# Head-then-tap logits, 32 handed rows, two more absolute sums on ScalarE and a new order in a pre-norm dynamic-convolution and ternary-FFN kernel

**Profiler page.** How to read it: one execution, slowest core, us unless ns; L and a number is a source line. 1 busy time by engine, 2 the same in 40 slices (tenths; PEclk the granted TensorE clock), 3 DMA queues, 4 the chain that set the end, 5 groups by cost and what they waited for, 6 DMA issues and landing times.

```text
span 189.3 us, 4517 instructions; the slowest of 8 cores (183.3 to 189.3 us)
## 1 busy us (share of the span) xinstructions
PE 139.8 (74%) x1410; PEld 83.1 (44%) x1410; DVE 137.6 (73%) x229; ACT 125.2 (66%) x134; POOL 107.0 (57%) x159
## 2 busy tenths in 40 slices
PE   0000287508385759998879799999999999999991
PEld 0000142204253545564546466566567566665440
DVE  2123456887968999979877998998889996676441
ACT  0460458558687886697985798497979888765420
POOL 7500403232544266869866488628489899966640
PEclk9999999975559966999999999999999999999999
DMA  5959999965456548338458679657441525322243
GB/s 121 226 187 361 301 294 287 334 236 140 167 122 176 177 98 227 120 84 265 105 136 283 189 238 287 212 165 254 121 150 55 197 66 202 99 114 111 111 185 152
DMA packets 14506, 34.81 MB, mean 184 GB/s; under 512 B 2610, under 2 KB 5170, under 8 KB 13970
## 3 DMA queue, kind: packets, MB, share of 16 engines
q1 hardware_dynamic: 14482, 34.52, 59.0%
HBM read 19.46 MB, written 10.98 MB: 161 GB/s over the span
## 4 chain that ended last, share of the span: by engine, by line
PE 46%; DMA 17%; ACT 9%; issue 9%; DVE 6%; SPq 5%; POOLq 4%; POOL 2%; DVEq 0%; ACTq 0%
PE ps_ff L620 23%; DMA xs<-x 13%; PE ps_wp L569 8%; PE ps_bt L581 6%; PE ps_pa L597 3%; PE ps_t L557 3%; ACT xn L467 3%; PE ps_t L607 3%; DMA stage<-wn 3%; POOLq L282 2%; ACT xnT L474 2%; POOLq L284 2%; DMA bn<-stage 2%; ACT wtern L526 2%; ACT bts L489 2%
## 5 line engine op out<-in xcount | busy, mean ns | idle before, releaser
L620 PE MATMUL ps_ff<-wtern,xn2T 128*128 128x512 bf16 x256 | 59.7, 379 | 1.5 <-ACT xn2T L502 1.4
L316 POOL TENSOR_TENSOR xs<-xs,biasb 128x1024 f32<-128x1024 f32 x16 | 37.8, 2365 | 12.8 <-ACT xn L495 12.8
L569 PE MATMUL ps_wp<-wlb,xnT 128*128 128x496 bf16 x128 | 37.0, 443 | 5.6 <-ACT xnT L474 5.6
L557 PE MATMUL ps_t<-ident,xn 128*128 128x128 bf16 x128 | 12.0, 248 | 32.9 <-ACT xn L467 32.9
L489 ACT COPY bts<-ps_bt 128x1024 bf16<-128x1024 bf16 x32 | 32.2, 1008 | 4.7 <-PE ps_bt L581 4.7
L620 PEld LDWEIGHTS ps_ff<-wtern,xn2T 128*128 128x128 bf16 x256 | 23.9, 98 | 25.9 <-issue 1.8
L403 DVE TENSOR_TENSOR xs<-ps_ff,xs 128x512 f32<-128x512 f32 x32 | 21.7, 683 | 13.7 <-PE ps_ff L620 13.7
L467 ACT ACTIVATE xn<-xs,nm,rs 128x1024 bf16<-128x1024 f32 x16 | 19.9, 1242 | 17.8 <-POOL nm L285 17.6
L306 POOL TENSOR_TENSOR wn<-ex,recs 128x496 bf16<-128x496 f32 x16 | 19.9, 1241 | 12.6 <-DVE recs L398 9.4
L581 PE MATMUL ps_bt<-ident,bn 128*128 128x128 bf16 x256 | 23.1, 237 | 3.3 <-ACT bts L489 3.3
L557 PEld LDWEIGHTS ps_t<-ident,xn 128*128 128x128 bf16 x128 | 9.7, 112 | 36.0 <-issue 35.3
(11 more groups left out here) (46 smaller groups left out, 197.8 us busy)
## 6 DMA issues: line engine op xcount, KB each, us to landing
xs<-x SPq DMA_DIRECT2D x16, 512.0 KB, 5.3
out<-xs SPq DMA_DIRECT2D x16, 512.0 KB, 3.2
xs<-wt SPq DMA_DIRECT2D x4, 1024.0 KB, 14.1
bn<-stage SPq DMA_DIRECT2D x64, 64.0 KB, 2.2
xhs<-xn SPq DMA_DIRECT2D x31, 128.0 KB, 2.8
wlf<-wl SPq DMA_DIRECT2D x4, 496.0 KB, 7.7
stage<-wn SPq DMA_DIRECT2D x16, 124.0 KB, 2.6
stage<-zero SPq DMA_DIRECT2D x1, 544.0 KB
```

Of the source, the lines that this page charges most:

```text
L316: gpsimd.tensor_tensor(xs_t(i), xs_t(i), biasb[:], ALU.add).then_inc(s_ba, 1)
L557: mm = tensor.transpose(ps_t1[:, cc * 128:(cc + 1) * 128], src[:, cc * 128:(cc + 1) * 128], ident[:])
L569: mm = tensor.matmul(ps_wp[:, 0:F], xnT[:, o + cc * 128:o + (cc + 1) * 128], wlb[:, cc * F:(cc + 1) * F], start=(cc == 0), stop=(cc == NC8 ...
L620: mm = tensor.matmul(ps_ff[hf][:], xn2T[:, o + cc * 128:o + (cc + 1) * 128], wtern[:, cc * C + 512 * hf:cc * C + 512 * hf + 512], start=(c ...
```

**Starting point.**

- Median of 3 runs: 189.76 us (189.57 to 189.82)
- Profiled execution: 190.97 us
- Span of its slowest core (core 2): 189.3 us; the eight run from 183.3 to 189.3
- Busy: PE / DVE / ACT / POOL: 139.8 / 137.6 / 125.2 / 107.0 us
- Chain that ended last, by engine: PE 46%, DMA 17%, ACT 9%, issue 9%
- A store of 512 KB, issue to landing: 3.2 us (median)

**Reference program.**

```python
x = x + attn(layernorm(x), w_lin)                 # x: (4, 4096, 1024)
x = x + ffn(layernorm(x), weight, alpha, bias)
# attn: w = softmax over 31 taps of einsum(x, w_lin), 16 heads;
#       out[t, h] = sum over taps of w[t, h, k] * x[t - 30 + k, h]  (64 channels a head)
# ffn:  delta = 0.7 * mean(abs(weight)); w_t = +1 / -1 / 0 by weight against delta
#       out = x @ (w_t * alpha).T + bias
```

**Change tried.** Logits and exponentials are kept with the 31 taps of a head side by side, so the exponential and the row sum run over contiguous elements, while the subtraction of the maximum and the weight product read with a stride. `half_shift` hands on 32 rows of a tile to the next instead of 64; the 32 rows above are zeroed once in each of the 13 slots by GpSimd. ScalarE takes six of eight absolute sums instead of four. The last tile is stored in two halves. The lists of all five engines are in another order.

```diff
-    ex = al("ex", [128, 2 * K * EPITCH], F32)
+    ex = al("ex", [128, 2 * F], F32)
 # half_shift
-                sync.dma_start(xhs[0:64, j * C:(j + 1) * C],
-                               xn[64:128, (i % NX1) * C:(i % NX1 + 1) * C]).then_inc(s_hs[j], 16)
+                sync.dma_start(xhs[32:64, j * C:(j + 1) * C],
+                               xn[96:128, (i % NX1) * C:(i % NX1 + 1) * C]).then_inc(s_hs[j], 16)
+        def store_half(hf):
+            sync.wait_ge(s_out, 2 * (NT - 1) + hf + 1)
+            sync.dma_start(out_d[T - 128:T, 512 * hf:512 * hf + 512],
+                           xs_t(NT - 1, 512 * hf, 512)).then_inc(s_od[(NT - 1) % 4], 16)
 # SyncE, the beginning
-        load_halo(); load_wl(0); load_wl(1); load_wl(2); load_wl(3); load_alpha(); load_x(0); clear_stage()
-        load_x(1); load_wt(0); load_x(2); load_wt(1); half_shift(0); load_wt(2); half_shift(1); load_x(3)
-        load_wt(3); half_shift(2); stage_write(0); load_x(4); load_bias(); stage_write(1); half_shift(3)
-        stage_read(0); load_x(5); stage_write(2); stage_read(1); half_shift(4); stage_read(2); load_x(6)
+        load_x(0); load_halo(); load_x(1); load_wl(0); load_x(2); load_wl(1); load_x(3); load_wl(2)
+        load_wl(3); load_x(4); load_wt(0); load_x(5); clear_stage(); load_wt(1); load_wt(2); load_wt(3)
+        load_x(6); stage_write(0); load_x(7); half_shift(0); stage_write(1); stage_read(0); stage_read(1)
+        half_shift(1); load_x(8); half_shift(2); stage_write(2); load_alpha(); load_x(9); stage_write(3)
...
+        store_half(0); store_half(1)
 # GpSimd
-        gpsimd.memset(xhs[0:32, 0:C], 0.0)
+        def clear_half(i):
+            gpsimd.memset(xhs[0:32, i * C:(i + 1) * C], 0.0)
+            gpsimd.drain().then_inc(s_zh, 1)
 # weights_mul, the exponentials' operand
-                bass.AP(ex, e, [[2 * K * EPITCH, 128], [EPITCH, K], [1, H]]),
+                bass.AP(ex, e, [[2 * F, 128], [1, K], [K, H]]),
 # less_max
-            vector.tensor_tensor(bass.AP(lg, (i % 2) * F, [[2 * F, 128], [H, K], [1, H]]),
-                                 bass.AP(ps_wp, 0, [[512, 128], [H, K], [1, H]]),
-                                 bass.AP(mx, (i % NSM) * H, [[NSM * H, 128], [0, K], [1, H]]),
+            vector.tensor_tensor(bass.AP(lg, (i % 2) * F, [[2 * F, 128], [K, H], [1, K]]),
+                                 bass.AP(ps_wp, 0, [[512, 128], [1, H], [H, K]]),
+                                 bass.AP(mx, (i % NSM) * H, [[NSM * H, 128], [1, H], [0, K]]),
 # row_sums
-                                 bass.AP(ex, e, [[2 * K * EPITCH, 128], [1, H], [EPITCH, K]]), AX.X, ALU.add,
+                                 bass.AP(ex, e, [[2 * F, 128], [K, H], [1, K]]), AX.X, ALU.add,
 # exps
-            scalar.activation(bass.AP(ex, e, [[2 * K * EPITCH, 128], [EPITCH, K], [1, H]]),
-                              bass.AP(lg, o, [[2 * F, 128], [H, K], [1, H]]), ACT.Exp).then_inc(s_ex, 1)
+            scalar.activation(ex[:, e:e + F], lg[:, o:o + F], ACT.Exp).then_inc(s_ex, 1)
 # VectorE, abs_total
-            vector.wait_ge(s_absv, 4)
-            vector.wait_ge(s_absa, 4)
+            vector.wait_ge(s_absv, 2)
+            vector.wait_ge(s_absa, 6)
 # TensorE, aggregate
+            if i < NX1:
+                tensor.wait_ge(s_zh, i + 1)
```

**Effect.** Faster: a run takes 3.5% less time than it did.

The changed kernel takes 184.91 us in the median of four runs (182.64 to 185.85), against 189.79 us before (four runs too; the table of the time before has three of them). Two of the four runs were disturbed; the ratio, which leaves them out, is 0.9654 with a 95% interval of 0.9547 to 0.9762, so the change is worth 4.5 to 8.6 us. The profiled execution took 184.35 us, its slowest core 182.8 us (189.3 before).

The account below looks back on a forecast made before the run. TensorE, starved up to about 100 us and full afterwards, was to pass front gains on almost one for one. Terms 3 + 11 + 1 = 15 us at most, half counted, about 7 us: 182.5 us, range 176.5 to 188.5.

Parts of the forecast that it names:

- the half: Whole sum: of 15 us at most only half counted, about 7 us, for busy DMA engines and a nearly full VectorE.
- A full TensorE behind the front hands every gain on: From about 100 us TensorE is full, so what the front gives back moves the end almost one for one.
- The first projection 2 to 4 us earlier: Front: new load order, all of wl still needed (4.1 MB, 13 to 18 us); counted as 3 us.
- 11 us of waits behind norm1 would mostly go: Front: TensorE's transposes wait for norm1; beyond the first wait, the other 11 us should mostly go.
- Part of the low clock would go: TensorE at 40 to 60 us: once fed, part of the low clock, 0.57, should go; no gain stated.
- VectorE 7 us lighter: VectorE: two absolute sums of about 1.2 us fewer, row sums 0.3 us less each, 7 us in all.
- GpSimd has room before 100 us: GpSimd: room before 100 us for twelve clears of 0.94 us and a strided weight product, 1.24 us before.
- The last store in halves is worth under 1 us: End of the kernel: halving the last store gains under 1 us, entered in the sum as 1.
- The rival, a queue that stops at x tile 8: Queue awaits first ternary slice, delaying stage writes; GpSimd clears and strided products delay weights: about 192 us; slower 0.09.

**Why the prediction was right, and where its reasons were not.**

**The main cause.** The kernel became faster mainly because its first projection (the first matrix product with wl) ends earlier on the slowest core, at 22.9 us instead of 27.7, and everything after it moved along: of the 6.5 us by which that core's span shrank, 4.8 lie in front of that point and 1.7 behind it (161.6 us before, 159.9 after). It takes the load list and the engines' lists at once: in the new kernel the x tiles are issued ahead of wl, and VectorE and ScalarE take x tile 0 ahead of the casts of wl. With wl issued first in the changed kernel, the first projection ended at 27.4 us and the time was 188.52 us, a ratio of 0.996 to the kernel before instead of 0.965. With the early loads alone and the other engines' old lists, it ended at 32.7 us and the time was 194.49 us. The new order without the other parts took 183.83 us, a ratio of 0.9745.

**Forecast and size.** I forecast 182.5 us in a range of 176.5 to 188.5, faster by 7 us; the median came to 184.91 us, and the ratio puts the gain at 4.5 to 8.6 us. Direction and size hold, but the size partly by luck. The sum was 3 us for the first projection, 11 for the waits behind norm1 and 1 for the last store, and half of it was counted. Measured, the three are 4.8, 0.7 and at most 0.6: one term too small, one nearly nothing, and the half, which was a guess, made up for it.

**A full TensorE behind the front hands every gain on.** Right. TensorE is busy 25.00 of 25.00 us late in the old kernel and 24.77 of 25.00 in the new, and a delay put back into the front came out at the end of the slowest core: with wl issued first, the first projection ended 4.5 us later and the span was 4.4 us longer. It does not hold on every core; on two of the eight cores the span grew by less than 1 us, for a delay of about 5.

**The first projection 2 to 4 us earlier.** Right in direction, a little too small: 4.8 us. I had the 4.1 MB that must land first take 13 to 18 us at 228 to 308 GB/s, and a faster rate is not what made the difference: the last piece of wl landed at 4.86 + 14.67 = 19.5 us, later than x tile 0 did in the old kernel (17.1 us). What the forecast left out is the work behind the last input. In the old kernel x tile 0 came last, and statistics, normalization, transposes, their evacuation and the whole projection followed it, 10.5 us from 17.1 to 27.7. In the new one all but a cast and half of the projection was done when wl landed, and 3.4 us followed.

**11 us of waits behind norm1 would mostly go.** This is the term that failed, in size and in cause. The waits did go, from 11.1 us to none after the first, but TensorE's other waits rose by 10.4 us, from 12.7 to 23.1: for the transposes that ScalarE copies out (5.6 to 7.3), for the bands read back from the staging buffer (4.7, none before), for the logits' subtraction (2.5, none before). Net 0.7 us. I read this as norm1 having been merely the last of several inputs that came late, with the softmax and staging path close behind; no run shows that by itself. Nor were late x tiles the cause: with the early loads in the old order the 5.1 us wait for tile 3's norm1 stayed, because its statistics stand behind an absolute sum, a row sum and a reciprocal in VectorE's list. (The forecast also had x tile 5 moving before any wt; in the new list it is issued behind the first slice of wt.) In that same kernel the statistics of x tile 0, the first load of all, started at 22.30 us, right behind a cast that had waited for wl. Perfetto Trace Analysis in the Trainium skill (Tensor Engine Instruction) says that ScalarE, VectorE and GpSimd are strict FIFO (first in, first out); the trace agrees, with that start at 22.30 us.

**Part of the low clock would go.** Hardly. The granted clock between 40 and 60 us was 0.66 instead of 0.57, and 0.83 in both between 60 and 80; TensorE's busy time for the same work is 140.6 us, against 139.8, so no time came back that way.

**VectorE 7 us lighter.** It became 5.2 us lighter, and the row sums shrank as estimated, 995 to 655 ns; the ternary step took 2.5 us back. But lighter was worth nothing: the layout alone, in the old order, took 189.87 us, a ratio of 1.0005. An engine whose busy slices read 8 and 9 beside TensorE's was still not what the next step waited for.

**GpSimd has room before 100 us.** True only of the new order. There the twelve clears are free: without them the changed kernel takes 183.88 us, with the same ratio to the kernel before, 0.966 and 0.965. In the old order, each put right behind a weight product, several stood ahead of norm1 statistics that were ready, at about 1.1 us each, and with the layout and the halved store the kernel took 195.5 us; with the layout alone it took 189.87 us. Busy share (57%) said "room", the place in the list decided.

**The last store in halves is worth under 1 us.** Consistent: from the last addition's end to the span's end the profile has 3.0 us before and 2.4 after. It was not run alone.

**The rival, a queue that stops at x tile 8.** It did not come about: SyncE waited 1.5 us in all for ternary slices. Its waits for the weight products did grow, from 23.0 to 43.3 us, but 13.2 of that is the first one, which the queue reaches early, and the kernel became faster all the same.

**What stays open.** From the first projection on, the slowest cores of the four kernels in the new order take 159.8 to 160.4 us and those of three of the four in the old order 160.5 to 161.6; in the mean of the eight cores it is 159.0 us in the changed kernel against 160.1 before. These are single executions. They hint at one or two microseconds from the rest of the order and the last store; no run isolates it. The two absolute sums that moved to ScalarE were never run apart from the new lists, nor was the order of any one engine.

**What to carry to other kernels.**

When a late stretch is full on one engine, find the first piece of work that engine cannot start without, and time its inputs to the end of the last one: here the end of the first projection plus 160 us gave the span of the slowest core in seven kernels out of eight, to within 2 us. Count, too, how much work is left behind the last input: here it fell from 10.5 to 3.4 us. Moving the loads up alone did harm here, because the lists of the engines between them and TensorE still took the data in the old order. Look at all cores before calling a delay fully handed on. A wait that disappears can come back under another releaser, as 10.4 of 11.1 us did here, so sum all waits of the engine and not only the one to be removed.

**What was unexpected on the hardware.**

The strided read cost GpSimd about as much as the contiguous read saved VectorE: the product went from 1,241 to 1,536 ns, the row sum from 995 to 655 ns. ScalarE's exponential stayed at 617 ns, which says nothing about strides: its operands were contiguous in the old layout too, only in the other order. VectorE's subtraction of the maximum did change to a strided read of PSUM, and went from 670 to 667 ns. VectorE's ternary step, whose instruction did not change, has a median of 1,276 ns in both kernels but ranges up to 2,303 ns after (1,285 before), which took back 2.5 us (10.1 to 12.6) of what VectorE saved. Three of the eight were slow (1.83, 2.30 and 2.22 us), and each began while a GpSimd weight product was running: at 50.06 us beside one from 49.31, at 58.56 beside one from 58.28, at 71.46 beside one from 71.10. In the kernel with the new order alone the same holds for its four slow ones (1.78 to 2.04 us). In the old kernel no ternary step overlaps a weight product. That the two steps hold each other up is the likely reading, but no run tests it.
